# Who bounds the two sides of an expert's gated unit: a transformer block on one NeuronCore

## The chip, the cores and the metric

The kernel runs on one core of one Trainium2 chip. The metric is the device time of one execution in microseconds (us). TensorE (PE in the rows) does matrix products, VectorE (DVE), ScalarE (ACT) and GpSimd (POOL) work element by element, and SyncE (SP) starts most transfers. Each engine runs its own instructions in program order, and engines wait for each other by semaphores.

## The reference

A block with attention and then a mixture of eight experts plus a shared one. `x` has 8 sequences of 256 tokens with 128 features. The attention part has 16 heads of 8 features. The part that matters here:

```python
def swiglu(h):
    g = jnp.minimum(h[..., ::2], LIMIT)          # LIMIT = 7.0
    l = jnp.clip(h[..., 1::2], -LIMIT, LIMIT)
    return g * jax.nn.sigmoid(ALPHA * g) * (l + 1.0)   # ALPHA = 1.702

h1 = jnp.einsum('td,efd->etf', xt, w1) + b1[:, None, :]
h3 = jnp.einsum('td,efd->etf', xt, w3) + b3[:, None, :]
a = swiglu(h1 * h3)
y = jnp.einsum('etf,edf->etd', a, w2) + b2[:, None, :]
routed = jnp.einsum('te,etd->td', cw, y)          # cw: weight of each token's two best experts, else 0
shared = swiglu((xt @ sw1.T + sb1) * (xt @ sw3.T + sb3)) @ sw2.T + sb2
x = x + gb * (routed + shared)
```

## The kernel before

**Stages.** The first half, some 185 us, is attention, software-pipelined over the 8 sequences. The second is the expert stage, to which the change belongs. It goes through 4 chunks (`c`) of 512 tokens and in each through 9 experts (`n`; n = 0 is the shared one): 36 steps, numbered k = 9 c + n. All tiles of a step are 128 features by 512 tokens in fp32.

**One step.** `g` is the gate side, `l` the linear side.

- TensorE (`first_layer`, lines L1167 to L1169): h1 and h3 of the g side, then of the l side, each as three products of split operands; twelve matrix products of 512 columns a step. Each side takes two of six PSUM banks, and a bank pair comes free when VectorE has read it three sides later. Then `second_layer` of the expert three steps back (L1445, an fp32 product, two instructions a step); at the first expert of a chunk the biases come before it (L1440).
- ScalarE: h1 + b1 of the g side (`t1g`, L741), the sigmoid of the step before (`sg`, L774), h1 + b1 of the l side (`t1l`, L749).
- VectorE: `pg` = (h3 + b3) t1g (L1091), the bound of `pg` at 7 in place (L1094), then for the step before X = (pl + 1) X (`weighted`, L1139), then `pl` = (h3 + b3) t1l (L1099) and its clip in place (L1102).
- GpSimd: the product X sg of the step before (`gate`, L546), then X = pg times the routing weights (`expert`, L537), which lie in `cwB`, broadcast to all partitions by a transfer from DRAM. The shared expert has no such product.

`t1g`, `t1l`, `pg`, `pl`, `X`, `sg` and `av` are rings of R = 3 tiles, all cut from one tensor `F`, so rows show every one of them as F.

**Order.** It is written by hand: each engine's loop over k fixes its queue, and `beside(half_step)` puts other work between, at numbers such as RES_BY (the residual of the last sequence), VARC_BY, SCORE_BY, TOP_BY and WEIGHT_BY (VectorE's routing of the fourth chunk, whose attention output is late). GpSimd has three rounds of a Newton iteration (`newton`, lines L469 to L475) beside the steps 11, 12 and 13. The tables of numbers do not change.

Of the kernel before, what the change touches and what calls it, by code (L numbers as in the profile page):

```python
# [25 lines left out]
def block_kernel(nc, x_d, w4_d, cT_d, wmod_d, w13_d, w2_d, b13_d, b2_d, sb2_d, gw_d, gb_d, ident_d, cols_d, rev_d, y_d):  # L26
    fp32, f32r = mybir.dt.float32, mybir.dt.float32r
    ALU, ACT, AX = mybir.AluOpType, mybir.ActivationFunctionType, mybir.AxisListType
    P = 128
# [12 lines left out]
    NX = NE + 1  # L42
    CT = 4
    CW = CT * P
    NC = NT // CT
    ALPHA, LIMIT = 1.702, 7.0
# [34 lines left out]
    DMA = 16  # L81
# [5 lines left out]
    with ctx:  # L87
        def sb(name, shape, dt=fp32):
            return ctx.enter_context(nc.sbuf_tensor(name, shape, dt))

        def sem(name):
            return ctx.enter_context(nc.semaphore(name))
# [26 lines left out]
        cols = sb("cols", [P, 3 + J])  # L119
        rev = sb("rev", [P, NE])  # L120
        zcol = sb("zcol", [P, 1])
        xn = sb("xn", [P, TB, D])
        hf = [sb(f"hf{n}", [P, S]) for n in range(2)]
        hh = [sb(f"hh{n}", [P, S], f32r) for n in range(2)]
# [31 lines left out]
        R = 3  # L156
        t1g, t1l, pg, pl, X, sg, av = [[F[:, R * k + n, :] for n in range(R)] for k in range(7)]
        cwB = sb("cwB", [P, R, CW])
# [111 lines left out]
        cwB_in = [sem(f"cwB_in{n}") for n in range(R)]  # L270
# [4 lines left out]
        pg_ready = sem("pg_ready")  # L275
        gm_ready = sem("gm_ready")
        pl_ready = sem("pl_ready")
        lc_ready = sem("lc_ready")
        sg_ready = sem("sg_ready")
        x_ready = sem("x_ready")  # L280
        yx_ready = sem("yx_ready")
        a_ready = sem("a_ready")
# [11 lines left out]
        def later(value):  # L294

            return not isinstance(value, int) or value > 0
# [3 lines left out]
        def x_before(c, n):  # L300

            return NE * c + (n - R if n >= R else n - R + 1)
# [126 lines left out]
        @block.gpsimd  # L429
        def _(pool):  # L430
            pool.memset(zcol[:], 0.0)
            for n in range(2):
                pool.memset(V[n], 0.0).then_inc(idle_zero, 1)
            pool.wait_ge(idle_zero, 2)
# [28 lines left out]
            def newton(part, n):  # L463

                T = var_tiles[part]
                step = 12 * part + 4 * n
                if n == 0:
                    pool.wait_ge(seed2_done, part + 1)
                pool.tensor_tensor(shift1[:, T], rstd2[:, T], rstd2[:, T], ALU.mult).then_inc(newton2, 1)  # L469
                pool.wait_ge(newton2, step + 1)  # L470
                pool.tensor_tensor(shift1[:, T], shift1[:, T], std2[:, T], ALU.mult).then_inc(newton2, 1)
                pool.wait_ge(newton2, step + 2)
                pool.tensor_scalar(shift1[:, T], shift1[:, T], -0.5, 1.5, ALU.mult, ALU.add).then_inc(newton2, 1)
                pool.wait_ge(newton2, step + 3)
                pool.tensor_tensor(rstd2[:, T], rstd2[:, T], shift1[:, T], ALU.mult).then_inc(newton2, 1)  # L475
                pool.wait_ge(newton2, step + 4)
# [49 lines left out]
                body(b, b % 2)  # L526
            pool.wait_ge(pv_mm, G * NB)

            def expert(c, n):
                r = n % R  # L530
                k = NX * c + n
                if n > 0:
                    pool.wait_ge(gm_ready, k + 1)
                    pool.wait_ge(cwB_in[r], DMA * (len(range(r or R, NX, R)) * c + len(range(r or R, n + 1, R))))
                    if later(k - R + 1):
                        pool.wait_ge(a_ready, k - R + 1)
                    pool.tensor_tensor(X[r], pg[r], cwB[:, r, :], ALU.mult).then_inc(x_ready, 1)  # L537

            def gate(c, n):
                r = n % R  # L540
                k = NX * c + n
                pool.wait_ge(yx_ready, k + 1)
                pool.wait_ge(sg_ready, k + 1)
                if later(k - R + 1):
                    pool.wait_ge(w2_mm, k - R + 1)
                pool.tensor_tensor(av[r], X[r], sg[r], ALU.mult).then_inc(a_ready, 1)  # L546

            for c in range(NC):
                for n in range(NX):
                    if n > 0 or c > 0:  # L550
                        gate(c, n - 1) if n > 0 else gate(c - 1, NX - 1)
                    expert(c, n)
                    for k in range(3):
                        if NX * c + n == NEWTON_BY[k]:
                            newton(2, k)
                    if NX * c + n == NEWTON_BY[-1]:
                        shift2(2)
# [3 lines left out]
        def _(act):  # L561
# [166 lines left out]
            act.wait_ge(w13lo, NX)  # L728
            act.wait_ge(small_in, 6 * DMA)
            act.wait_ge(gb_ready, 1)  # L730

            def chunk(c):
                for n in range(NX):
# [34 lines left out]

            def sigmoid(c, n):
                k = NX * c + n  # L770
                act.wait_ge(gm_ready, k + 1)
                if later(k - R + 1):
                    act.wait_ge(a_ready, k - R + 1)
                act.activation(sg[n % R], pg[n % R], ACT.Sigmoid, scale=ALPHA).then_inc(sg_ready, 1)  # L774
# [17 lines left out]
        def _(dve):  # L792
# [179 lines left out]
            def h2_late_lo(c):  # L972
                dve.wait_ge(h2_late, 2)
                dve.tensor_tensor(H2l[c], hf2[c % 2], H2h[c].bitcast(fp32), ALU.subtract).then_inc(h2l_late, 1)
# [107 lines left out]
            def chunk(c):  # L1082
                for n in range(NX):
                    r = n % R
                    k = NX * c + n
                    dve.wait_ge(t1g_ready, k + 1)
                    if later(k - R + 1):
                        dve.wait_ge(sg_ready, k - R + 1)
                    if later(x_before(c, n)):
                        dve.wait_ge(x_ready, x_before(c, n))  # L1090
                    dve.scalar_tensor_tensor(out=pg[r], in0=bank[2 * ((2 * n) % R) + 1][:], scalar=b13[:, n, 2:3],  # L1091
                                           in1=t1g[r], op0=ALU.add, op1=ALU.mult).then_inc(pg_ready, 1)
                    dve.wait_ge(pg_ready, k + 1)
                    dve.tensor_scalar(pg[r], pg[r], LIMIT, None, ALU.min).then_inc(gm_ready, 1)  # L1094
                    if n > 0 or c > 0:
                        weighted(c, n - 1) if n > 0 else weighted(c - 1, NX - 1)
                    beside(2 * k)
                    dve.wait_ge(t1l_ready, k + 1)
                    dve.scalar_tensor_tensor(out=pl[r], in0=bank[2 * ((2 * n + 1) % R) + 1][:], scalar=b13[:, n, 3:4],  # L1099
                                           in1=t1l[r], op0=ALU.add, op1=ALU.mult).then_inc(pl_ready, 1)  # L1100
                    dve.wait_ge(pl_ready, k + 1)
                    dve.tensor_scalar(pl[r], pl[r], -LIMIT, LIMIT, ALU.max, ALU.min).then_inc(lc_ready, 1)  # L1102
                    if n == FINISH_AT and c > 0:
                        finish(c - 1)
                    beside(2 * k + 1)

            def beside(half_step):

                if half_step == DIV_BY:
                    divided(NB - 1, 0)  # L1110
                    divided(NB - 1, 1)
                if half_step == RES_BY:
                    residual(NB - 1)
                if half_step in ST2_BY:
                    stats2(NB - 2 + ST2_BY.index(half_step))
                if half_step == VARC_BY:
                    variances2(2)
                if half_step == H2L_BY:
                    h2_late_lo(EARLY)
                if half_step == LOG_BY:  # L1120
                    logits_less_max(1, (EARLY,))
                if half_step == SCORE_BY:
                    expert_scores(1)
                if half_step in TOP_BY:
                    top(1, TOP_BY.index(half_step))
                if half_step == WEIGHT_BY:
                    expert_weights(1)

            def weighted(c, n):

                r = n % R
                k = NX * c + n
                dve.wait_ge(lc_ready, k + 1)
                if n > 0:
                    dve.wait_ge(x_ready, NE * c + n)
                else:
                    if later(k - R + 1):
                        dve.wait_ge(a_ready, k - R + 1)
                dve.scalar_tensor_tensor(out=X[r], in0=pl[r], scalar=1.0, in1=X[r] if n > 0 else pg[r],  # L1139
                                       op0=ALU.add, op1=ALU.mult).then_inc(yx_ready, 1)  # L1140

            def finish(c):
# [8 lines left out]
            for c in range(NC):  # L1151
                chunk(c)
            weighted(NC - 1, NX - 1)

            dve.wait_ge(yx_ready, NX * NC)
            dve.wait_ge(sg_ready, NX * NC)
            dve.wait_ge(w2_mm, NX * NC - R)
            dve.tensor_tensor(av[(NX - 1) % R], X[(NX - 1) % R], sg[(NX - 1) % R], ALU.mult)\  # L1158
               .then_inc(last_a_ready, 1)
# [385 lines left out]
```

## Time and profile before

| | |
|---|---|
| median of 3 runs | 355.19 us (347.01, 355.19, 498.02) |
| profiled execution | 346.15 us, of it span 344.3 us |
| busy share of the span | PE 90%, DVE 83%, ACT 62%, POOL 59% |
| granted TensorE clock, mean | 0.973 of full speed |
| second product of step 1 starts | 205.38 us |
| second product of step 34 starts | 333.65 us |

Times in rows are microseconds from the start of the span. The profile shows one execution; its time is 1.85 us above its span. Matrix products are pipelined and their ends are modelled, so the distance from one start to another says more than a duration.

### The profile page before, as it was taken

What the parts mean: (1) busy time and instruction counts of PE and PEld (TensorE: products, weight loads), DVE (VectorE), ACT (ScalarE), POOL (GpSimd) and SP (SyncE); (2) the same over time, 40 slices, a digit from 0 to 9 for tenths busy, and PEclk for the clock granted to TensorE, in tenths of its full rate; (3) what the DMA queues carried; (4) which work ended last, traced back from release to release, by engine and by line L of the source; (5) the groups of instructions that cost most, each with busy time, mean ns of one, the idle gap of its engine ahead of it and who ended that gap; (6) DMA issues with size and microseconds to landing.
All of it is one profiled execution on the core that took longest, in us unless ns stands there. A gap on an engine that the chain in (4) does not pass through costs nothing.

```text
span 344.3 us, 6310 instructions
## 1 busy us (share of the span) xinstructions
PE 308.5 (90%) x1884; PEld 223.2 (65%) x1884; DVE 287.0 (83%) x566; ACT 215.2 (62%) x403; POOL 203.0 (59%) x291
## 2 busy tenths in 40 slices
PE   1696999989999999989989889999999997999973
PEld 1655766777677776757767657776767664776731
DVE  6789786888888888897858489999889999999981
ACT  4636787887878888767655624555475844564531
POOL 2175557574747567588540267648975754757760
PEclk9969999999999999999999989999999999999995
DMA  6810000100000000000000222123222112132300
GB/s 199 304 51 5 3 4 20 47 2 5 4 0 5 2 2 2 2 4 4 5 0 2 94 67 76 34 72 59 63 65 92 49 44 82 44 61 84 100 0 30
DMA packets 9435, 15.39 MB, mean 45 GB/s; under 512 B 3096, under 2 KB 3616, under 8 KB 9280
## 3 DMA queue, kind: packets, MB, share of 16 engines
q1 hardware_dynamic: 9264, 14.80, 14.2%
q8 instruction: 13, 0.21, 0.3%
q10 hardware_dynamic: 144, 0.26, 0.3%
q14 instruction: 14, 0.11, 0.2%
HBM read 13.67 MB, written 1.12 MB: 43 GB/s over the span
## 4 chain that ended last, share of the span: by engine, by line
PE 54%; DVE 21%; issue 9%; POOL 7%; ACT 5%; DMA 3%; POOLq 1%; ACTq 0%; DVEq 0%
PE bank L1261 9%; PE bank L1167 8%; PE bank L1233 7%; PE bank L1169 7%; PE bank L1168 7%; DVE M L875 5%; PE bank L1445 5%; PE bank L1245 5%; POOL F L537 3%; POOL F L546 2%; DVE F L1139 2%; DVE F L1091 2%; DVE F L1099 2%; ACT F L625 1%; PE bank L1293 1%
## 5 line engine op out<-in xcount | busy, mean ns | idle before, releaser
L875 DVE TENSOR_REDUCE M<-bank 128x2 f32<-128x512 f32 x128 | 85.8, 683 | 20.0 <-PE bank L1233 19.6
L625 ACT ACTIVATE F<-bank 128x512 f32<-128x512 f32 x128 | 73.5, 599 | 11.5 <-PE bank L1245 9.7
L546 POOL TENSOR_TENSOR F<-F 128x512 f32<-128x512 f32 x35 | 45.9, 1312 | 56.1 <-DVE F L1139 44.1
L1233 PE MATMUL bank<-Kx,Qst 128*128 128x512 f32 x128 | 59.8, 470 | 7.0 <-DVE M L875 6.4
L741 ACT ACTIVATE F<-bank,b 128x512 f32<-128x512 f32 x36 | 24.8, 689 | 56.1 <-PE bank L1169 56.1
L1245 PE MATMUL bank<-Qst,Kx 128*128 128x256 f32 x256 | 51.9, 285 | 0.1
L1245 PEld LDWEIGHTS bank<-Qst,Kx 128*128 128x128 f32 x256 | 46.9, 189 | 5.9 <-ACT F L625 0.8
L537 POOL TENSOR_TENSOR F<-F,cwB 128x512 f32<-128x512 f32 x32 | 46.2, 1444 | 4.3 <-DMA cwB<-cw_scratch 4.3
L459 POOL TENSOR_SCALAR Kx<-stage,cols 128x256 fp32r<-128x256 f32 x96 | 45.3, 490 | 0.0
L1445 PE MATMUL bank<-F,w 128*128 128x512 f32 x72 | 39.2, 629 | 3.3 <-DVE F L1158 1.8
L456 POOL TENSOR_TENSOR Qst<-stage,zcol 128x256 fp32r<-128x256 f32 x24 | 14.7, 613 | 44.3 <-DVE stage L858 44.3
L1167 PE MATMUL bank<-Kx,w13h 128*128 128x512 f32 x72 | 35.0, 486 | 2.6 <-DVE F L1091 2.5
L1261 PE MATMUL bank<-F,Vb 128*32 128x256 f32 x512 | 34.3, 385 | 2.9 <-ACT F L625 2.9
L1233 PEld LDWEIGHTS bank<-Kx,Qst 128*128 128x128 f32 x128 | 24.9, 194 | 17.1 <-DVE M L875 11.7
L608 ACT ACTIVATE hiS<-bank,cols 128x512 fp32r<-128x512 f32 x32 | 23.5, 733 | 18.2 <-PE bank L1169 15.4
L1167 PE MATMUL bank<-stage,w13h 128*128 128x512 f32 x72 | 34.3, 477 | 0.0
L1102 DVE TENSOR_SCALAR F<-F 128x512 f32<-128x512 f32 x36 | 31.1, 864 | 1.2
L1139 DVE SCALAR_TENSOR_TENSOR F<-F 128x512 f32<-128x512 f32 x36 | 24.6, 683 | 7.0 <-POOL F L537 7.0
L749 ACT ACTIVATE F<-bank,b 128x512 f32<-128x512 f32 x36 | 24.7, 686 | 7.4 <-PE bank L1169 5.9
L1168 PE MATMUL bank<-stage,w13l 128*128 128x512 f32 x72 | 28.5, 395 | 0.0
L1091 DVE SCALAR_TENSOR_TENSOR F<-bank,b,F 128x512 f32<-128x512 f32 x36 | 26.7, 742 | 2.1 <-ACT F L741 1.8
L1169 PE MATMUL bank<-stage,w13h 128*128 128x512 f32 x72 | 28.3, 394 | 0.0
(145 smaller groups left out, 626.3 us busy)
## 6 DMA issues: line engine op xcount, KB each, us to landing
cwB<-cw_scratch SPq DMA_DIRECT2D x32, 256.0 KB, 3.3
F<-in_w SPq DMA_DIRECT2D x1, 2304.0 KB, 11.4
Qst<-mhl SPq DMA_DIRECT2D x64, 4.0 KB
out_y<-ga_b SPq DMA_DIRECT2D x4, 256.0 KB, 3.5
xs<-in_x SPq DMA_DIRECT2D x3, 256.0 KB, 5.6
w<-in_w SPq DMA_DIRECT2D x1, 576.0 KB, 12.3
ga_b<-ga_scratch SPq DMA_DIRECT2D x1, 512.0 KB, 4.6
xs<-in_x ACTq DMA_DIRECT2D x1, 256.0 KB, 3.8
```

The source lines that it names most:

```text
L459: last = pool.tensor_scalar(Kx[:, par, J * g + j, :], stage[:, 1, g, :].bitcast(fp32), cols[:, 3 + j:4 + j], 0.0, ALU.mult, ALU.add)
L537: pool.tensor_tensor(X[r], pg[r], cwB[:, r, :], ALU.mult).then_inc(x_ready, 1)
L546: pool.tensor_tensor(av[r], X[r], sg[r], ALU.mult).then_inc(a_ready, 1)
L625: act.activation(pt[i % PE_RING], bank[ST_BANK + i % 2][:], ACT.Exp, scale=SCALE)\
L875: dve.tensor_reduce(out=M[:, par, i % 2, 2 * (i // 2):2 * (i // 2) + 2], in_=bank[S_BANK + i % 2][:].rearrange("p (a k) -> p a k", a=2), a ...
L1167: pe.matmul(out, hi, rhi, start=True, stop=False)
L1168: pe.matmul(out, lo, rhi, start=False, stop=False)
L1169: return pe.matmul(out, hi, rlo, start=False, stop=True)
L1233: pe.matmul(bank[S_BANK + i % 2][:], Qst[par][:, g, qt * P:(qt + 1) * P], Kx[:, par, 2 * pair:2 * pair + 2, :].rearrange("p a b -> p (a b) ...
L1245: last = pe.matmul(bank[ST_BANK + h % 2][:, k * S:(k + 1) * S], Kx[:, par, h, k * P:(k + 1) * P], Qst[par][:, h // J, :], start=True, stop ...
L1261: last = pe.matmul(bank[PV_BANK][32 * j:32 * j + 32, (g % 2) * S:(g % 2 + 1) * S], V[par][:, k, h, :], pt[h % PE_RING][:, k * S:(k + 1) * ...
L1445: last = pe.matmul(bank[Y_BANK][:], w2[:, n, :], av[n % R], start=False, stop=n == NX - 1)
```

## The change

Three steps of the unit change hands. GpSimd's product of gate and routing weights and VectorE's bound of the gate become one VectorE instruction, min(pg, 7) cwB, written to `X`; for the shared expert it is the bound alone. The clip of the linear side goes from VectorE to GpSimd. The sigmoid now reads the unbounded `pg`, and GpSimd bounds its result in place by sigmoid(1.702 times 7), a per-partition column `top_sig` that ScalarE computes once, ahead of the expert stage; the sigmoid rises with its argument, so the bound may stand behind it as well as ahead of it.

```diff
@@ GpSimd
+            pool.memset(limit[:], LIMIT).then_inc(limit_set, 1)
...
-            def expert(c, n):
-                if n > 0:
-                    pool.wait_ge(gm_ready, k + 1)
-                    pool.wait_ge(cwB_in[r], ...)
-                    pool.tensor_tensor(X[r], pg[r], cwB[:, r, :], ALU.mult).then_inc(x_ready, 1)
+            def clipped(c, n):
+                pool.wait_ge(pl_ready, k + 1)
+                pool.tensor_scalar(pl[r], pl[r], -LIMIT, LIMIT, ALU.max, ALU.min).then_inc(lc_ready, 1)
+            def bounded(c, n):
+                pool.wait_ge(sg_ready, k + 1)
+                pool.tensor_scalar(sg[n % R], sg[n % R], top_sig[:], 1.0, ALU.min, ALU.mult).then_inc(sg_min, 1)
             def gate(c, n):
                 pool.wait_ge(yx_ready, k + 1)
-                pool.wait_ge(sg_ready, k + 1)
+                pool.wait_ge(sg_min, k + 1)
...
                         gate(c, n - 1) if n > 0 else gate(c - 1, NX - 1)
-                    expert(c, n)
+                    bounded(c, n)
+                    clipped(c, n)
@@ ScalarE
+            act.activation(top_sig[:], limit[:], ACT.Sigmoid, scale=ALPHA).then_inc(top_ready, 1)
...
             def sigmoid(c, n):
-                act.wait_ge(gm_ready, k + 1)
+                act.wait_ge(pg_ready, k + 1)
@@ VectorE, one step
-                    dve.wait_ge(pg_ready, k + 1)
-                    dve.tensor_scalar(pg[r], pg[r], LIMIT, None, ALU.min).then_inc(gm_ready, 1)
                     if n > 0 or c > 0:
                         weighted(c, n - 1) if n > 0 else weighted(c - 1, NX - 1)
+                    expert(c, n)
                     beside(2 * k)
...
-                    dve.wait_ge(pl_ready, k + 1)
-                    dve.tensor_scalar(pl[r], pl[r], -LIMIT, LIMIT, ALU.max, ALU.min).then_inc(lc_ready, 1)
...
+            def expert(c, n):
+                dve.wait_ge(pg_ready, k + 1)
+                if later(k - R + 1):
+                    dve.wait_ge(a_ready, k - R + 1)
+                if n == 0:
+                    dve.tensor_scalar(X[r], pg[r], LIMIT, None, ALU.min).then_inc(gm_ready, 1)
+                else:
+                    dve.wait_ge(cwB_in[r], ...)
+                    dve.scalar_tensor_tensor(out=X[r], in0=pg[r], scalar=LIMIT, in1=cwB[:, r, :], op0=ALU.min,
+                                             op1=ALU.mult).then_inc(x_ready, 1)
```

VectorE in the steady part of a chunk, before: two steps. L1091 is `pg`, L1094 its bound, L1139 `weighted` of the step before, L1099 `pl`, L1102 its clip.

```order
L1091 SCALAR_TENSOR_TENSOR F<-bank,b,F 128x512
L1094 TENSOR_SCALAR F<-F 128x512
L1139 SCALAR_TENSOR_TENSOR F<-F 128x512
L1099 SCALAR_TENSOR_TENSOR F<-bank,b,F 128x512
L1102 TENSOR_SCALAR F<-F 128x512
L1091 SCALAR_TENSOR_TENSOR F<-bank,b,F 128x512
L1094 TENSOR_SCALAR F<-F 128x512
L1139 SCALAR_TENSOR_TENSOR F<-F 128x512
```

And in the changed kernel: L1101 is `pg`, L1159 `weighted` of the step before, L1147 the new product, L1108 `pl`.

```order
L1101 SCALAR_TENSOR_TENSOR F<-bank,b,F 128x512
L1159 SCALAR_TENSOR_TENSOR F<-F 128x512
L1147 SCALAR_TENSOR_TENSOR F<-F,cwB 128x512
L1108 SCALAR_TENSOR_TENSOR F<-bank,b,F 128x512
L1101 SCALAR_TENSOR_TENSOR F<-bank,b,F 128x512
L1159 SCALAR_TENSOR_TENSOR F<-F 128x512
L1147 SCALAR_TENSOR_TENSOR F<-F,cwB 128x512
L1108 SCALAR_TENSOR_TENSOR F<-bank,b,F 128x512
```

A step goes from five instructions to four, and the new product stands right behind `weighted`.

GpSimd around the Newton rounds of steps 12 and 13, before: L546 is `gate`, L537 the product with `cwB`.

```order
L546 TENSOR_TENSOR F<-F 128x512
L537 TENSOR_TENSOR F<-F,cwB 128x512
L469 TENSOR_TENSOR shift<-rstd 128x4
L471 TENSOR_TENSOR shift<-shift,std 128x4
L473 TENSOR_SCALAR shift<-shift 128x4
L475 TENSOR_TENSOR rstd<-rstd,shift 128x4
L546 TENSOR_TENSOR F<-F 128x512
L537 TENSOR_TENSOR F<-F,cwB 128x512
```

The same place in the changed kernel: L554 is `gate`, L545 the bound of the sigmoid, L539 the clip.

```order
L554 TENSOR_TENSOR F<-F 128x512
L545 TENSOR_SCALAR F<-F,top_sig 128x512
L539 TENSOR_SCALAR F<-F 128x512
L475 TENSOR_TENSOR shift<-rstd 128x4
L477 TENSOR_TENSOR shift<-shift,std 128x4
L479 TENSOR_SCALAR shift<-shift 128x4
L481 TENSOR_TENSOR rstd<-rstd,shift 128x4
L554 TENSOR_TENSOR F<-F 128x512
L545 TENSOR_SCALAR F<-F,top_sig 128x512
L539 TENSOR_SCALAR F<-F 128x512
```

A two-input instruction has given way to two with one input, and the clip stands last ahead of the next `gate`.

## Rows read from the trace of the kernel before

**Rows 1.** The page, part 1: busy us, share of the span, count of instructions.

```profile
PE 308.5 (90%) x1884; PEld 223.2 (65%) x1884; DVE 287.0 (83%) x566; ACT 215.2 (62%) x403; POOL 203.0 (59%) x291
```

**Rows 2.** One stretch: length, PE, PEld, DVE, ACT, POOL busy, then TensorE's clock.

```profile
292.00:324.00 32.00, 32.00 (x124) 22.43 (x123) 31.38 (x45) 17.27 (x28) 22.91 (x17) 1.00 0.25 68
```

**Rows 3.** The two largest waits of TensorE from 199 us on: total, times, longest.

```profile
PE bank L1440 <- DVE cc L891: 2.6, 1, 2.6
PE bank L1167 <- DVE F L1091: 2.5, 2, 1.9
```

**Rows 4.** Timeline of TensorE, second products: start, duration, instruction.

```profile
205.38 1.02 PE L1445 MATMUL bank<-F,w 128*128 128x512 f32 x2
...
295.93 1.02 PE L1445 MATMUL bank<-F,w 128*128 128x512 f32 x2
299.56 1.02 PE L1445 MATMUL bank<-F,w 128*128 128x512 f32 x2
...
333.65 1.12 PE L1445 MATMUL bank<-F,w 128*128 128x512 f32 x2 [1.53 <-POOL F L546]
```

**Rows 5.** Timeline of VectorE and GpSimd over one step in the steady part.

```profile
255.32 0.68 DVE L1139 SCALAR_TENSOR_TENSOR F<-F 128x512 f32<-128x512 f32 x1
...
256.08 1.27 POOL L546 TENSOR_TENSOR F<-F 128x512 f32<-128x512 f32 x1 [0.96 <-DVE F L1139]
...
256.70 0.94 DVE L1102 TENSOR_SCALAR F<-F 128x512 f32<-128x512 f32 x1
...
257.32 1.48 POOL L537 TENSOR_TENSOR F<-F,cwB 128x512 f32<-128x512 f32 x1
...
257.56 0.74 DVE L1091 SCALAR_TENSOR_TENSOR F<-bank,b,F 128x512 f32<-128x512 f32 x1
...
258.34 0.74 DVE L1094 TENSOR_SCALAR F<-F 128x512 f32<-128x512 f32 x1
...
259.00 0.68 DVE L1139 SCALAR_TENSOR_TENSOR F<-F 128x512 f32<-128x512 f32 x1
...
259.76 1.28 POOL L546 TENSOR_TENSOR F<-F 128x512 f32<-128x512 f32 x1 [0.97 <-DVE F L1139]
```

**Rows 6.** GpSimd's groups by shape: count, busy us, mean ns, idle before them.

```profile
L459 POOL TENSOR_SCALAR Kx<-stage,cols 128x256 fp32r<-128x256 f32 x96 | 45.3, 490 | 0.0
...
L440 POOL TENSOR_SCALAR w13h<-F 128x512 fp32r<-128x512 f32 x9 | 6.4, 710 | 0.0
...
L490 POOL TENSOR_SCALAR hiS<-xs,mv,rstd 128x128 f32<-128x128 f32 x8 | 6.3, 796 | 0.1
...
L496 POOL TENSOR_SCALAR stage<-gaB 128x512 fp32r<-128x512 f32 x2 | 1.3, 638 | 0.1
...
L473 POOL TENSOR_SCALAR shift<-shift 128x4 f32<-128x4 f32 x6 | 1.2, 198 | 0.5
```

**Rows 7.** Timeline: one meeting of VectorE and GpSimd in the attention part.

```profile
75.93 0.50 DVE L846 TENSOR_TENSOR hl<-hf,hh 128x256 fp32r<-128x256 f32 x1 [0.47 <-ACT hh L600]
76.12 0.78 POOL L440 TENSOR_SCALAR w13h<-F 128x512 fp32r<-128x512 f32 x1
```

**Rows 8.** Timeline around the routing of the fourth chunk.

```profile
275.92 1.21 DVE L1003 TENSOR_TENSOR xn<-lg,gbb 128x32 f32<-128x32 f32 x1
...
276.55 1.02 PE L1445 MATMUL bank<-F,w 128*128 128x512 f32 x2
...
292.34 1.02 PE L1445 MATMUL bank<-F,w 128*128 128x512 f32 x2
```

**Rows 9.** Timeline of GpSimd, first and last instruction of a Newton round.

```profile
237.55 0.38 POOL L469 TENSOR_TENSOR shift<-rstd 128x4 f32<-128x4 f32 x1
...
238.90 0.20 POOL L475 TENSOR_TENSOR rstd<-rstd,shift 128x4 f32<-128x4 f32 x1
```

**Rows 10.** Timeline at the start of the expert stage.

```profile
188.20 1.28 ACT L774 ACT_TABLE_LOAD   x1
...
195.87 1.27 POOL L537 TENSOR_TENSOR F<-F,cwB 128x512 f32<-128x512 f32 x1 [4.28 <-DMA cwB<-cw_scratch]
```

More of the change, by code:

```diff
@@ L121, in block_kernel @@
         zcol = sb("zcol", [P, 1])
+        limit = sb("limit", [P, 1])
+        top_sig = sb("top_sig", [P, 1])
         xn = sb("xn", [P, TB, D])
@@ L279, in block_kernel @@
         sg_ready = sem("sg_ready")
+        sg_min = sem("sg_min")
+        limit_set = sem("limit_set")
+        top_ready = sem("top_ready")
         x_ready = sem("x_ready")
@@ L527, in _ @@
             pool.wait_ge(pv_mm, G * NB)
-            def expert(c, n):
+            def clipped(c, n):
                 r = n % R
                 k = NX * c + n
-                if n > 0:
-                    pool.wait_ge(gm_ready, k + 1)
-                    pool.wait_ge(cwB_in[r], DMA * (len(range(r or R, NX, R)) * c + len(range(r or R, n + 1, R))))
-                    if later(k - R + 1):
-                        pool.wait_ge(a_ready, k - R + 1)
-                    pool.tensor_tensor(X[r], pg[r], cwB[:, r, :], ALU.mult).then_inc(x_ready, 1)
+                pool.wait_ge(pl_ready, k + 1)
+                pool.tensor_scalar(pl[r], pl[r], -LIMIT, LIMIT, ALU.max, ALU.min).then_inc(lc_ready, 1)
+            def bounded(c, n):
+                k = NX * c + n
+                pool.wait_ge(sg_ready, k + 1)
+                pool.tensor_scalar(sg[n % R], sg[n % R], top_sig[:], 1.0, ALU.min, ALU.mult).then_inc(sg_min, 1)
             def gate(c, n):
@@ L546, in gate @@
                 pool.tensor_tensor(av[r], X[r], sg[r], ALU.mult).then_inc(a_ready, 1)
+            pool.wait_ge(top_ready, 1)
             for c in range(NC):
@@ L730, in _ @@
             act.wait_ge(gb_ready, 1)
+            act.wait_ge(limit_set, 1)
+            act.activation(top_sig[:], limit[:], ACT.Sigmoid, scale=ALPHA).then_inc(top_ready, 1)
             def chunk(c):
@@ L1088, in chunk @@
                         dve.wait_ge(sg_ready, k - R + 1)
-                    if later(x_before(c, n)):
-                        dve.wait_ge(x_ready, x_before(c, n))
                     dve.scalar_tensor_tensor(out=pg[r], in0=bank[2 * ((2 * n) % R) + 1][:], scalar=b13[:, n, 2:3],
                                            in1=t1g[r], op0=ALU.add, op1=ALU.mult).then_inc(pg_ready, 1)
-                    dve.wait_ge(pg_ready, k + 1)
-                    dve.tensor_scalar(pg[r], pg[r], LIMIT, None, ALU.min).then_inc(gm_ready, 1)
                     if n > 0 or c > 0:
                         weighted(c, n - 1) if n > 0 else weighted(c - 1, NX - 1)
+                    expert(c, n)
                     beside(2 * k)
@@ L1127, in beside @@
                     expert_weights(1)
+            def expert(c, n):
+                r = n % R
+                k = NX * c + n
+                dve.wait_ge(pg_ready, k + 1)
[4 more added lines that the diff above has]
+                else:
+                    dve.wait_ge(cwB_in[r], DMA * (len(range(r or R, NX, R)) * c + len(range(r or R, n + 1, R))))
+                    dve.scalar_tensor_tensor(out=X[r], in0=pg[r], scalar=LIMIT, in1=cwB[:, r, :], op0=ALU.min,
+                                             op1=ALU.mult).then_inc(x_ready, 1)
             def weighted(c, n):
@@ L1136, in weighted @@
                 else:
-                    if later(k - R + 1):
-                        dve.wait_ge(a_ready, k - R + 1)
-                dve.scalar_tensor_tensor(out=X[r], in0=pl[r], scalar=1.0, in1=X[r] if n > 0 else pg[r],
+                    dve.wait_ge(gm_ready, c + 1)
+                dve.scalar_tensor_tensor(out=X[r], in0=pl[r], scalar=1.0, in1=X[r],
                                        op0=ALU.add, op1=ALU.mult).then_inc(yx_ready, 1)
@@ L1155, in _ @@
             dve.wait_ge(yx_ready, NX * NC)
-            dve.wait_ge(sg_ready, NX * NC)
+            dve.wait_ge(sg_min, NX * NC)
             dve.wait_ge(w2_mm, NX * NC - R)
```

## The prediction

> **What bounds the kernel now.** I read the busy shares first: TensorE 90%, VectorE 83%, GpSimd 59% [rows 1]. They are means over two halves, and only the expert stage changes, so I went on with one stretch of it. From 292 to 324 us TensorE is busy 32.00 of 32.00 us at the full clock and VectorE 31.38 [rows 2]. Both look full, so the next view is TensorE's waits: from 199 us on the largest is 2.6 us, once, at the start of the stage, and the next 2.5 us in two waits [rows 3]. The second products, one a step, start 3.63 us apart in the steady part, 295.93 to 299.56 [rows 4]. TensorE hardly waits, so 3.63 us is about what a step's fourteen products cost it, and no relief of VectorE goes below that. Over the whole stage step 1's second product starts at 205.38 and step 34's at 333.65 [rows 4]: 128.27 us for 33 steps, 3.89 each. Of the 0.26 above 3.63 most is other TensorE work (bias products, transposes). The one place with time to win is the routing of the fourth chunk: three steps from 276.55 to 292.34, 15.79 us [rows 8] where three times 3.63 is 10.9; the transposes that lie there cost some 0.6, which leaves about 4.3.
>
> The timeline of VectorE and GpSimd shows a second ring, nearly as long as TensorE's. `weighted` (L1139) starts at 255.32 and again at 259.00, 3.68 later [rows 5]. In between GpSimd runs gate (1.27) and, 0.03 before its end, the product with cwB (1.48), which ends at 258.80; VectorE's bound, issued at 258.34, ends at 259.08, only 0.28 after it, and `weighted` follows. So VectorE's bound had stood still until GpSimd was done. The clip does the same behind gate: issued at 256.70, it ends at 257.64, 0.29 after gate's end at 257.35. These two VectorE instructions and GpSimd's exclude each other. It holds for a VectorE instruction with two inputs in SBUF too: with L846 running from 75.93 to 76.43, GpSimd's L440 issued at 76.12 takes 0.78 [rows 7], where the same kind of copy alone takes 0.62 to 0.64 (L496: 0.638) [rows 6]. `pg` and `pl`, which read one input from PSUM, always take 0.74 [rows 5].
>
> **What the change takes from VectorE.** The bound (0.74 with its wait) and the clip (0.94) go, the new product comes [rows 5]. It is of `weighted`'s kind and shape, so 0.68, of which 0.60 until the next one starts (258.34 + 0.74 overlaps 259.00 by 0.08). VectorE's step is then 0.60 + 0.60 + 0.74 + 0.74 = 2.7 us of 3.7: it stops being full.
>
> **What it does to GpSimd.** Out goes 1.48 (1.27 without the wait for the clip), in come the bound of the sigmoid and the clip, each 128x512 with one SBUF input. No row shows min or max on GpSimd. The nearest in shape, count of inputs and count of operations is L496, 0.638, or 0.62 at best (L440 outside meetings). Nearest but for shape with a column operand is L459: 0.49 for 256 elements [rows 6]; between L473's 0.198 at 4 elements and 0.638 at 512, a plain copy of 256 would be 0.42, so the column costs some 0.07. I take 0.63 for the clip and 0.71 for the sigmoid's bound, 0.60 and 0.79 being the ends if operation and meeting cost nothing or as much as in rows 7; L490, at 0.796 for 128 elements, is the far upper end, and gets a rival of its own.
>
> **What it does to the ring.** This is the term that decides. `weighted`(k) needs the clip of k, now on GpSimd; gate(k) needs `weighted`(k); and GpSimd runs gate(k), bound(k+1), clip(k+1) in this order, so the next `weighted` needs all three. The wait that the change adds is thus VectorE's at `weighted` for GpSimd's clip, with the new product, `pl` and, over `pl`, TensorE's banks queued behind it. The new product starts 0.60 after `weighted`, before gate can (0.08 after its end, 259.68 to 259.76 [rows 5]), and has two SBUF inputs, so gate stands still until it ends, 1.28 after `weighted` began. Gate then ends 1.16 later, as L537 did behind the clip (257.64 to 258.80 [rows 5]). The ring: 0.60 + 0.68 + 1.16 - 0.03 + 0.71 - 0.03 + 0.63 + 0.08 = 3.80 us a step. TensorE's 3.63 lies 0.17 under it. `pl` ends some 1.95 after `weighted` begins and `pg` 2.7, so the clip (from 3.0) finds its input, and both banks are free in time; no other ring is longer.
>
> Here the trace speaks as a rule of the Trainium skill does ("Perfetto Trace Analysis", section on optimizing Scalar/DVE operations): as GpSimd and VectorE share an SBUF port, moving work between those two may not help. By that rule alone the sum would be no change; the trace agrees, with the 0.28 and 0.29 above.
>
> **The sum, against the profiled 346.15 us.** 33 steps at 3.80 are 125.4. The shared expert's step has a plain bound (some 0.25 shorter) in place of the product, three times: -0.75. TensorE's bias products and transposes now fall into its 0.17 of slack and into the banks already free, so I charge nothing; without that cover they are the 0.26 a step named above, in all 8. VectorE's routing of the fourth chunk has about 1.0 us of VectorE's slack a step, but some of its small instructions have two SBUF inputs and stand behind GpSimd (L1003: 1.21 for 32 elements [rows 8]), which keeps `pl` and so the clip waiting: I keep 3 of the 4.3. Residual and variances: 0.7. The three Newton rounds on GpSimd, 1.55 us each (237.55 to 239.10 [rows 9]), lie between clip and gate, where 1.36 us (0.60 + 0.68 + 0.08) are covered, but VectorE's two-input pair holds them off there: some 0.8 over, three times, is 2.5. Together 125.4 - 0.75 + 3 + 0.7 + 2.5 = 130.85, or +2.6 on 128.27.
>
> Ahead of that, VectorE now waits for the first cwB ahead of step 1's `pl`; before, GpSimd waited for it until 195.87 [rows 10]. Against it, ScalarE's table load, 1.28 us at 188.20 in front of the copy that leads to cwB [rows 10], moves ahead of the stage. The two cancel within about 1 us. At the end the last clip and bound stand behind gate of step 34: some +0.4. The forecast is 346.15 + 3.0 = 349. The median of the three runs shown, 355.19, lies between runs of 347.01 and 498.02; the profiled time is near the lowest, and I predict on its footing. The case's own range: both ends of GpSimd's prices are (0.60 + 0.60) and (0.79 + 0.79) against 1.34, a ring of 3.66 to 4.04, -4.6 to +8: 344 to 357.
>
> **Rivals.** (a) GpSimd's gate is not held by the new product, or the product slips elsewhere. The ring is then 0.68 + 0.08 + 1.27 - 0.03 + 0.71 - 0.03 + 0.63 + 0.08 = 3.39, TensorE's 3.63 bounds everything, and the routing's 4.3 and some smaller stalls go: 341. Against it speak the 0.28, 0.29 and 0.78 of rows 5 and 7.
>
> (b) Min and max are slow on GpSimd. The only row there whose operations are not a multiply and an add is L490, a subtract and a multiply with two columns: 0.796 for 128 elements [rows 6]. Less 0.20 of floor and 0.14 for two columns that is 3.6 ns an element, against 0.86 for L496. At that price each new instruction takes some 2.0 us, the ring is 2.46 + 4.1 = 6.5 and the time 346 + 34 x 2.7 = 438; half-way, at 1.2 each, 2.46 + 2.4 = 4.9 and 386. This is the mechanism on the slower side; it decides from 0.83 each, where the ring passes 4.1 and the time 2% over before. For it: L490. Against it: L490 may be slow by its two columns.
> A rule of the Trainium skill bears on this ("GPSIMD Engine Reference", section on elementwise cycle accounting): with at most two operations an element costs 1.03 cycles. Worked out for 512 elements at 1.2 GHz that is an estimate of 0.44 us and the floor on top; L496 agrees, L490 does not, and by the rule this rival would fall away.
>
> (c) Holding each other off costs more than counted: routing, Newton rounds and residual stand behind each other twice, 8 to 14 us: 360.
>
> **How the numbers follow.** Forecast 55%, (a) 12%, (b) 25% (half of it below 400 us), (c) 8%. The range 341 to 382 takes in the forecast, most of (a), (c) and the mild part of (b); the forecast's own range is 344 to 357. A measurement here tells about 2% from no change, so faster is under 339.2 and slower over 353.1. Faster 5%: the tail of (a). Slower 45%: (b), (c) and the upper end of the forecast, 12%. Within 2%: 50%.
>
> **What would show it.** Right: GpSimd's one-input instructions near 0.63 and 0.71, `weighted` starting some 3.8 us apart with its idle time ended by the clip, gate at about 1.85 instead of 1.28, VectorE some 1 us idle a step, TensorE waiting 0.1 to 0.2 a step. Wrong: GpSimd's two at over 0.85, gate at 1.28, or steps of 3.63.

## The result, and the profile after

The changed kernel takes 437.06 us, the median of four runs (432.77 to 439.97); the kernel before takes 351.67 in the runs beside it (347.01, 348.15, 355.19, 498.02). The ratio is 1.253, 95% interval 1.235 to 1.272, slower by a quarter; it is taken over the fast runs alone, 432.77, 436.19 and 437.93 against 347.01 and 348.15, as the others lie over 1.5% above the fastest of their kernel. The profiled execution is one of 432.77 us with a span of 431.0. The time lies outside the predicted range (341 to 382) and close to 438, the price that rival (b) gave.

The whole difference is in the expert stage. The page's groups by line, for GpSimd and for `weighted` (L1159):

```profile
L1159 DVE SCALAR_TENSOR_TENSOR F<-F 128x512 f32<-128x512 f32 x36 | 24.9, 692 | 127.7 <-POOL F L539 127.7
...
L545 POOL TENSOR_SCALAR F<-F,top_sig 128x512 f32<-128x512 f32 x36 | 73.1, 2030 | 10.5 <-ACT F L786 10.5
...
L554 POOL TENSOR_TENSOR F<-F 128x512 f32<-128x512 f32 x35 | 55.4, 1582 | 26.1 <-DVE F L1159 25.9
L539 POOL TENSOR_SCALAR F<-F 128x512 f32<-128x512 f32 x36 | 69.3, 1925 | 2.9
```

The bound of the sigmoid (L545) costs 2.03 us and the clip (L539) 1.925, where the forecast had 0.71 and 0.63. The 2.03 is a mean over bounds that VectorE held off (up to 2.43) and others; the plain one takes 2.00. VectorE idles 127.7 us ahead of `weighted`, all of it ended by the clip: the wait that the prediction named. The same stretch as in [rows 2], 292 to 324 us, has TensorE busy 22.80 of 32 us instead of all of it, VectorE 14.76 instead of 31.38, GpSimd 27.56 instead of 22.91, and TensorE's clock falls to 0.89 of full speed while it waits:

```profile
292.00:324.00 32.00, 22.80 (x75) 15.29 (x75) 14.76 (x23) 13.51 (x23) 27.56 (x16) 0.89 0.17 41
```

The largest wait of TensorE from 199 us on, to be held against [rows 3], is 55.6 us for `pl` (L1108), which stands in VectorE's queue behind the blocked `weighted`.

```profile
PE bank L1187 <- DVE F L1108: 55.6, 27, 4.2
```

One turn of the ring in the timeline answers to [rows 5]:

```profile
299.35 0.69 DVE L1159 SCALAR_TENSOR_TENSOR F<-F 128x512 f32<-128x512 f32 x1 [3.83 <-POOL F L539]
...
299.95 0.68 DVE L1147 SCALAR_TENSOR_TENSOR F<-F,cwB 128x512 f32<-128x512 f32 x1
300.12 1.65 POOL L554 TENSOR_TENSOR F<-F 128x512 f32<-128x512 f32 x1 [0.81 <-DVE F L1159]
...
301.76 2.00 POOL L545 TENSOR_SCALAR F<-F,top_sig 128x512 f32<-128x512 f32 x1
...
303.84 1.93 POOL L539 TENSOR_SCALAR F<-F 128x512 f32<-128x512 f32 x1
...
305.80 0.69 DVE L1159 SCALAR_TENSOR_TENSOR F<-F 128x512 f32<-128x512 f32 x1 [3.84 <-POOL F L539]
```

From 299.35 to 305.80 is 6.45 us, and apart from the two prices every piece is within 0.11 us of the one forecast: the product starts 0.60 after `weighted`, gate takes 1.65 which fits standing still until the product is done, and bound and clip follow one behind the other, with 0.08 between them where 0.03 of overlap was forecast.

The second products answer to [rows 4]: step 1 at 208.38, step 34 at 417.79, 209.41 us for 33 steps where it was 128.27. That is +81.1; +3.0 comes ahead of step 1 and +2.6 behind step 34, together the 86.7 us between the spans.

```profile
208.38 1.02 PE L1465 MATMUL bank<-F,w 128*128 128x512 f32 x2
...
417.79 2.07 PE L1465 MATMUL bank<-F,w 128*128 128x512 f32 x2 [5.31 <-POOL F L554]
```

### The profile page after: what moved, and what is told of

Read it like the earlier page. It is cut to its first block and busy times, and to the rows that moved or that the text cites. A ratio compares the mean times of both kernels' runs of the same rounds, so it can differ in the third digit from the quotient of the medians.

```text
span 431.0 us, 6319 instructions
## 1 busy us (share of the span) xinstructions
PE 334.3 (78%) x1884; PEld 236.0 (55%) x1884; DVE 257.2 (60%) x530; ACT 215.0 (50%) x404; POOL 309.9 (72%) x332
## 5 line engine op out<-in xcount | busy, mean ns | idle before, releaser
L1159 DVE SCALAR_TENSOR_TENSOR F<-F 128x512 f32<-128x512 f32 x36 | 24.9, 692 | 127.7 <-POOL F L539 127.7
L753 ACT ACTIVATE F<-bank,b 128x512 f32<-128x512 f32 x36 | 24.8, 688 | 123.9 <-PE bank L1189 123.9
L545 POOL TENSOR_SCALAR F<-F,top_sig 128x512 f32<-128x512 f32 x36 | 73.1, 2030 | 10.5 <-ACT F L786 10.5
L554 POOL TENSOR_TENSOR F<-F 128x512 f32<-128x512 f32 x35 | 55.4, 1582 | 26.1 <-DVE F L1159 25.9
L539 POOL TENSOR_SCALAR F<-F 128x512 f32<-128x512 f32 x36 | 69.3, 1925 | 2.9
L1187 PE MATMUL bank<-Kx,w13h 128*128 128x512 f32 x72 | 35.4, 491 | 32.3 <-DVE F L1108 32.1
L1187 PE MATMUL bank<-stage,w13h 128*128 128x512 f32 x72 | 34.5, 479 | 26.4 <-DVE F L1108 26.4
L1187 PEld LDWEIGHTS bank<-Kx,w13h 128*128 128x128 f32 x72 | 16.1, 223 | 48.6 <-DVE F L1108 38.7
L1187 PEld LDWEIGHTS bank<-stage,w13h 128*128 128x128 f32 x72 | 15.5, 215 | 39.9 <-DVE F L1108 34.3
L1189 PE MATMUL bank<-Kx,w13h 128*128 128x512 f32 x72 | 32.6, 452 | 0.0
L1188 PE MATMUL bank<-Kx,w13l 128*128 128x512 f32 x72 | 32.5, 451 | 0.0
```

Source lines behind the costliest of these rows:

```text
L539: pool.tensor_scalar(pl[r], pl[r], -LIMIT, LIMIT, ALU.max, ALU.min).then_inc(lc_ready, 1)
L545: pool.tensor_scalar(sg[n % R], sg[n % R], top_sig[:], 1.0, ALU.min, ALU.mult).then_inc(sg_min, 1)
L1187: pe.matmul(out, hi, rhi, start=True, stop=False)
L1189: return pe.matmul(out, hi, rlo, start=False, stop=True)
```

## The experiments

Eight kernels ran in two groups, each group on one chip beside the kernel before (347.61 and 348.03 us in the medians there). Lines are those of the kernel in question.

### A list of GpSimd's prices

```diff
             (the kernel before, at the end of GpSimd's program; three of thirteen)
+            pool.wait_ge(yo_ready, NC)
+            pool.tensor_scalar(F[:, 2, :], F[:, 0, :], -LIMIT, LIMIT, ALU.max, ALU.min)
+            pool.tensor_scalar(F[:, 9, :], F[:, 0, :], 1.0, 0.0, ALU.add, ALU.mult)
+            pool.tensor_scalar(F[:, 12, :], F[:, 0, :], 1.0, 1.0, ALU.subtract, ALU.mult)
...
```

> The kernel before, with thirteen GpSimd instructions added behind everything else, when VectorE is done and nothing can hold them; their results are not used. It is a list of prices. Theory A (only the pair multiply then add has a fast path on GpSimd, everything else costs some 3.4 to 3.6 ns an element): max/min on 512, 256 and 128 elements takes some 1.95, 1.1 and 0.65 us, min/mult 1.95, and subtract/mult and add/mult the same; mult/add 0.62, with a column 0.69. Theory B (min and max are slow as such): pairs with min or max 1.95, subtract/mult and add/mult 0.62. Rival C (the two instructions of the changed kernel are slow because VectorE holds them or because they work in place): all of them 0.6 to 0.7 here.

The timeline of GpSimd, all thirteen, with no other compute engine at work:

```profile
342.62 0.62 POOL L560 TENSOR_SCALAR F<-F 128x512 f32<-128x512 f32 x1 [6.62 <-DVE ga_b L1162]
343.32 1.93 POOL L562 TENSOR_SCALAR F<-F 128x512 f32<-128x512 f32 x1
345.31 1.06 POOL L563 TENSOR_SCALAR F<-F 128x256 f32<-128x256 f32 x1
346.44 0.64 POOL L564 TENSOR_SCALAR F<-F 128x128 f32<-128x128 f32 x1
347.15 2.00 POOL L565 TENSOR_SCALAR F<-F,cols 128x512 f32<-128x512 f32 x1
349.22 1.92 POOL L566 TENSOR_SCALAR F<-F 128x512 f32<-128x512 f32 x1
351.22 0.69 POOL L567 TENSOR_SCALAR F<-F,cols 128x512 f32<-128x512 f32 x1
351.90 2.08 POOL L568 TENSOR_SCALAR F<-F,mv,rstd 128x512 f32<-128x512 f32 x1
353.95 0.62 POOL L569 TENSOR_SCALAR F<-F 128x512 f32<-128x512 f32 x1
354.63 1.94 POOL L570 TENSOR_SCALAR F<-F 128x512 f32<-128x512 f32 x1
356.64 1.26 POOL L571 TENSOR_TENSOR F<-F 128x512 f32<-128x512 f32 x1
357.87 1.93 POOL L572 TENSOR_SCALAR F<-F 128x512 f32<-128x512 f32 x1
359.76 0.30 POOL L573 TENSOR_SCALAR F<-F 128x128 f32<-128x128 f32 x1
```

In order: multiply/add 0.62; max/min on 512, 256 and 128 elements 1.93, 1.06, 0.64; min with a column, then multiply 2.00; min/multiply 1.92; multiply with a column, then add 0.69; subtract/multiply with two columns 2.08; add/multiply 0.62; multiply/min 1.94; a two-input product 1.26; subtract/multiply 1.93; multiply/add on 128 elements 0.30. Rival C is out: alone and not in place they are as slow as in the changed kernel. Theory B is out too, as subtract is no faster than min. Theory A holds but for one entry, add/multiply, which is fast. So the list shows two prices: 0.62 for add and multiply in either order, 1.93 for the pairs with min, max or subtract; between 256 and 512 elements the slow one grows by (1.93 - 1.06)/256 = 3.4 ns an element, the fast one between 128 and 512 by 0.83. A column adds 0.07 to 0.08 in both. So L490 in [rows 6] was slow by its subtract, and its two columns cost no more than some 0.15.

### Both operations made cheap

```diff
-pool.tensor_scalar(pl[r], pl[r], -LIMIT, LIMIT, ALU.max, ALU.min)
+pool.tensor_scalar(pl[r], pl[r], 1.0, 0.0, ALU.mult, ALU.add)
-pool.tensor_scalar(sg[n % R], sg[n % R], top_sig[:], 1.0, ALU.min, ALU.mult)
+pool.tensor_scalar(sg[n % R], sg[n % R], 1.0, 0.0, ALU.mult, ALU.add)
```

> The changed kernel with the operations of GpSimd's two new instructions replaced by a multiply by 1 and an add of 0, on the same tiles, with the same waits and in the same order: the clip of the linear side and the bound of the sigmoid are left out. If the price of the operations is the whole miss, the ring is 0.60 + 0.68 + 1.16 - 0.03 + 0.63 + 0.63 and hops, 3.7 to 3.8 us a step, and the time 346 to 352. If the new waits and the shared port cost more than the forecast said, it stays above 357, and GpSimd's two instructions show over 0.8 us.

345.74 us (10 runs), ratio to before 0.994, interval 0.991 to 0.997. `weighted` starts 3.64 us apart:

```profile
258.77 0.69 DVE L1159 SCALAR_TENSOR_TENSOR F<-F 128x512 f32<-128x512 f32 x1 [1.03 <-POOL F L539]
259.38 0.69 DVE L1147 SCALAR_TENSOR_TENSOR F<-F,cwB 128x512 f32<-128x512 f32 x1
259.55 1.65 POOL L554 TENSOR_TENSOR F<-F 128x512 f32<-128x512 f32 x1 [0.81 <-DVE F L1159]
...
261.18 0.61 POOL L545 TENSOR_SCALAR F<-F 128x512 f32<-128x512 f32 x1
261.76 0.61 POOL L539 TENSOR_SCALAR F<-F 128x512 f32<-128x512 f32 x1
262.41 0.69 DVE L1159 SCALAR_TENSOR_TENSOR F<-F 128x512 f32<-128x512 f32 x1 [1.02 <-POOL F L539]
```

With the same waits, the same order and the same number of instructions, the 25% are gone. Without the high price of the two operations the rest of the change costs nothing; that the price costs a quarter, and not less, is the work of the ring, as the next experiments show. The time is just below the 346 to 352 that were expected. The rest of the forecast was some 4 us too high: it had +3.0, and the profiled execution here is 1.5 below the one before (344.67 against 346.15). The ring is 3.64 and not 3.80, as the column's 0.07 is absent here and the hops are shorter (the clip's end to `weighted` 0.04, not 0.08).

### Only the clip made cheap

```diff
-pool.tensor_scalar(pl[r], pl[r], -LIMIT, LIMIT, ALU.max, ALU.min)
+pool.tensor_scalar(pl[r], pl[r], 1.0, 0.0, ALU.mult, ALU.add)
```

> The changed kernel with only the clip of the linear side on GpSimd replaced by a multiply by 1 and an add of 0 (the clip is left out). The ring falls by the difference of one instruction, 1.93 to 0.63, from 6.45 to 5.15 us a step, and the time by some 34 x 1.3 = 44 us, to about 390. If GpSimd were not in a closed ring with VectorE, the gain would be smaller than the instruction's.

384.15 us (one run), and `weighted` starts 5.02 apart in the steady part, where some 390 and 5.15 were expected. Step by step, 6.45, 5.02, 3.64: 1.43 for the clip (of it 1.31 its price and some 0.1 the gap ahead of it, from 303.76 to 303.84 in the changed kernel) and 1.38 for the bound. What GpSimd's instruction costs is paid in full in every step, as in a closed ring.

### The product ahead of `weighted`

```diff
@@ on top of the kernel with both operations cheap; VectorE
+                    expert(c, n)
                     if n > 0 or c > 0:
                         weighted(c, n - 1) if n > 0 else weighted(c - 1, NX - 1)
-                    expert(c, n)
```

> As the kernel with both operations replaced (clip and bound left out), and VectorE's new product goes ahead of weighted instead of behind it. Theory (the product holds GpSimd's gate off by its two SBUF inputs): gate falls from about 1.64 to 1.27 us and its start stands 0.08 after weighted's end, so the ring is 0.68 + 0.08 + 1.27 + 0.63 + 0.63 and hops, some 3.4 us; TensorE's 3.63 then bounds and the time is 339 to 343. Rival (the position of the product does not matter, gate waits for something else): same time as with the order unchanged, and gate at 1.6.

346.8 us (10 runs, one of them 743.17), ratio to before 0.997 (0.994 to 1.001), where 339 to 343 were expected. Gate falls to 1.29 as theory said, but nothing is won: `weighted` still starts 3.71 us apart. The timeline shows where it went:

```profile
257.28 0.69 DVE L1159 SCALAR_TENSOR_TENSOR F<-F 128x512 f32<-128x512 f32 x1 [0.52 <-POOL F L539]
...
258.06 1.29 POOL L554 TENSOR_TENSOR F<-F 128x512 f32<-128x512 f32 x1 [0.81 <-DVE F L1159]
...
259.31 0.62 POOL L545 TENSOR_SCALAR F<-F 128x512 f32<-128x512 f32 x1
259.33 1.14 DVE L1147 SCALAR_TENSOR_TENSOR F<-F,cwB 128x512 f32<-128x512 f32 x1
259.90 1.06 POOL L539 TENSOR_SCALAR F<-F 128x512 f32<-128x512 f32 x1
260.99 0.69 DVE L1159 SCALAR_TENSOR_TENSOR F<-F 128x512 f32<-128x512 f32 x1 [0.52 <-POOL F L539]
```

The product now stands still behind the bound (1.14 for 0.68) and then holds the clip off (1.06 for 0.62). In both places it meets a GpSimd instruction. Rival (a), a ring of 3.39, did not come about in either order of VectorE's pair.

### The clip back on VectorE

```diff
@@ VectorE, behind pl
+                    dve.wait_ge(pl_ready, k + 1)
+                    dve.tensor_scalar(pl[r], pl[r], -LIMIT, LIMIT, ALU.max, ALU.min).then_inc(lc_ready, 1)
@@ GpSimd
-                    clipped(c, n)
```

> The changed kernel with the clip of the linear side back on VectorE, in place behind pl as in the kernel before; GpSimd keeps the slow bound of the sigmoid and gate. If the closed ring through VectorE's weighted is what makes the steps long, taking the clip out of it leaves GpSimd's own 2.0 + 1.6 and VectorE's instructions that exclude it, some 4.0 to 4.4 us a step, and 360 to 372 us. If only the sum of GpSimd's instructions counted (3.6 us), TensorE would bound and it would be 346.

351.89 us (one run). From step 22 to step 26 TensorE's second products start 3.62 to 3.63 us apart, as in the kernel before:

```profile
295.77 1.02 PE L1466 MATMUL bank<-F,w 128*128 128x512 f32 x2
299.39 1.02 PE L1466 MATMUL bank<-F,w 128*128 128x512 f32 x2
```

So in the steady steps TensorE bounds again, which is what the second expectation said, though its 346 was not reached; the first, 4.0 to 4.4 a step and 360 to 372, was missed altogether. From step 1 to step 34 it loses 5.7 us, above all between steps 12 and 13 (5.74 for 4.06) and between 32 and 34 (5.89 for 3.41, as the first layers run out). At the first of the two the Newton rounds finish late behind GpSimd's long bounds: ScalarE waits 3.51 us for their result and TensorE 1.46 for ScalarE. One 2 us instruction on GpSimd is bearable as long as `weighted` does not wait for it. VectorE's two-input instructions were not held off, as the first expectation had them:

```profile
299.01 1.02 DVE L1110 TENSOR_SCALAR F<-F 128x512 f32<-128x512 f32 x1
299.73 2.16 POOL L545 TENSOR_SCALAR F<-F,top_sig 128x512 f32<-128x512 f32 x1
...
300.61 0.68 DVE L1160 SCALAR_TENSOR_TENSOR F<-F 128x512 f32<-128x512 f32 x1
301.21 0.68 DVE L1148 SCALAR_TENSOR_TENSOR F<-F,cwB 128x512 f32<-128x512 f32 x1
...
302.03 1.29 POOL L554 TENSOR_TENSOR F<-F 128x512 f32<-128x512 f32 x1
```

`weighted` and the product run at their full speed inside the bound of the sigmoid. The last section returns to this.

### The clip ahead of the bound on GpSimd

```diff
-                    bounded(c, n)
                     clipped(c, n)
+                    bounded(c, n)
```

> The changed kernel with the clip of a step ahead of the bound of its sigmoid on GpSimd; nothing is left out. Theory of the semaphores alone: weighted waits only for the clip and can run beside the bound, the ring is GpSimd's 1.6 + 1.93 + 2.0 and hops, 5.6 us a step, and the time near 405. Theory of the shared port: weighted has two inputs in SBUF and is issued when the bound already runs, so it stands still until the bound ends; the step stays near 6.4 us and the time near 433, and weighted shows some 2.5 us instead of 0.69.

436.29 us (one run), steps of 6.54 to 6.55: no gain, near the time that the theory of the port gave (433), but not by its mechanism. `weighted` shows 0.69 and not 2.5; it starts first and holds the bound off.

```profile
310.37 1.93 POOL L539 TENSOR_SCALAR F<-F 128x512 f32<-128x512 f32 x1
312.33 0.69 DVE L1159 SCALAR_TENSOR_TENSOR F<-F 128x512 f32<-128x512 f32 x1 [3.95 <-POOL F L539]
312.39 3.02 POOL L545 TENSOR_SCALAR F<-F,top_sig 128x512 f32<-128x512 f32 x1
312.94 0.68 DVE L1147 SCALAR_TENSOR_TENSOR F<-F,cwB 128x512 f32<-128x512 f32 x1
...
318.87 0.69 DVE L1159 SCALAR_TENSOR_TENSOR F<-F 128x512 f32<-128x512 f32 x1 [2.60 <-POOL F L539]
```

The bound takes 3.02: its own 2.00, and 1.02 more while `weighted` and the product go first. In the changed kernel that time lies elsewhere: 0.81 of idling for `weighted` and 0.38 in gate (1.65 for 1.27).

### Without the bound of the sigmoid

```diff
@@ on top of the kernel with the clip back on VectorE; GpSimd
-                    bounded(c, n)
...
-                pool.wait_ge(sg_min, k + 1)
+                pool.wait_ge(sg_ready, k + 1)
```

> As clip_back, and the bound of the sigmoid is left out: the sigmoid of the unbounded gate is used (it differs from the bounded one by less than 7e-6, since the sigmoid of 11.9 is 0.99999). GpSimd keeps gate alone, so it holds the port for 1.27 us of a step, VectorE needs 3.0 to 3.2 us. TensorE bounds the steady steps at 3.63 as before; what is left to win are the steps with other VectorE work. Forecast 341 to 345 against 347.6 before. Rival: the stretch of the routing is bound by something else than VectorE and GpSimd's load, as in the kernel with both operations replaced, and it stays at 345 to 347.

339.38 us (6 runs), ratio to before 0.976 (0.972 to 0.981): faster by 2.4%, though the interval still takes in 2%. GpSimd has gate alone. The second products of steps 19 to 22, the routing of the fourth chunk, which lay from 276.55 to 292.34 before [rows 8]:

```profile
275.98 1.02 PE L1465 MATMUL bank<-F,w 128*128 128x512 f32 x2
...
288.47 1.02 PE L1465 MATMUL bank<-F,w 128*128 128x512 f32 x2
```

12.49 us in place of 15.79 are 3.3 of the 7.2 between the spans (344.3 to 337.1). The rest is spread over the stage, 1.4 more, and the tail behind the second product of step 34, 8.0 in place of 10.65, 2.6.

### The bound on ScalarE

```diff
@@ on top of the kernel without the bound; ScalarE
-act.activation(sg[n % R], pg[n % R], ACT.Sigmoid, scale=ALPHA).then_inc(sg_ready, 1)
+act.activation(sg[n % R], pg[n % R], ACT.Relu, bias=limit[:], scale=-1.0).then_inc(sg_min, 1)
+act.wait_ge(sg_min, k + 1)
+act.activation(sg[n % R], sg[n % R], ACT.Sigmoid, bias=top_in[:], scale=-ALPHA).then_inc(sg_ready, 1)
```

> As no_bound, but with the bound kept, on ScalarE: r = relu(7 - pg), then sigmoid(1.702 (7 - r)), two instructions in place of one. ScalarE goes from 2.0 to some 2.7 us a step, under TensorE's 3.63, and nobody waits for the sigmoid but gate. Same time as no_bound within 1 us. Rival: the second instruction comes ahead of t1l in ScalarE's queue and delays pl by 0.62 us a step, which shows as TensorE waiting for pl and 348 or more.

340.92 us (6 runs), ratio to before 0.980 (0.975 to 0.984). This version keeps every part of the computation and is faster than both kernels, though this interval takes in 2% too. The added instruction takes 0.71 us on an engine that is busy 71% of the span with it. The median is 1.5 us above that without the bound, a little more than forecast. In the profiled executions the spans differ by 2.5, and 2.1 of it lies ahead of step 1 (its second product starts at 207.57 and 205.46), where VectorE waits for the first `cwB` until 196.93 and 194.83; steps 1 to 34 take 123.90 and 123.60.

## Why the prediction was wrong

- **What bounds the kernel** was read rightly: TensorE at 3.63 a step, a ring between VectorE and GpSimd just beside it, and some 4 us to win in the routing of the fourth chunk. The version without the bound won 3.3 there.
- **VectorE's saving** came as forecast: its step is four instructions of 0.69 to 0.74, and it idles. In this kernel it was worth nothing.
- **The step that failed** is the price of GpSimd's two new instructions, "0.63 for the clip and 0.71 for the sigmoid's bound". They measured 1.925 and 2.03. The row had been chosen by shape and number of inputs (L496, a copy by multiply and add); the operation decides. L490 was the one row with another operation, and the text saw that it stood at 3.6 ns an element, but held that its two columns might be the reason and gave this case 25%. The list shows 3.4 ns an element and columns that cost 0.07 to 0.08.
- **Rival (b)** had the mechanism, and its 438 is near the median of 437.06, in part by luck. It was worked out on the profiled 346.15, and the profiled execution took 432.77. The half-way price of 386 starts from the forecast of 349, the 438 from 346; on one footing it would be 441.
- **The ring** held in its pieces. With the measured prices the prediction's formula gives 2.46 + 2.03 + 1.93 = 6.42 against 6.45. With cheap operations it gave 3.72 to 3.80 against 3.64.
- **Gate held off by the product** was right (1.65 for 1.27). The 1.85 among the signs was a slip: by the sum's own pieces gate, issued 0.76 after `weighted`, ends 2.44 after it, so 1.68.
- **Start and end** had been put at 0 and +0.4; they measured +3.0 and +2.6. The parts were not taken apart. Slow instructions alone do not make the +3.0: with the clip ahead of the bound, both slow, the second product of step 1 starts at 205.31, as before the change. With both cheap, start and end measured +0.9 and -1.6.
- **Newton rounds and routing.** The three Newton rounds were sized nearly right: `weighted` starts 7.31, 7.31 and 7.74 apart there instead of 6.45, 3.0 together for the 2.5 forecast. Of the routing's 4.3 us the forecast had let 1.3 go. In the kernel with cheap operations steps 19 to 22 take 14.88 us for 15.79, so 0.9 went, while the way from step 17 to 18 grew by 0.4. Small two-input instructions still stood behind GpSimd's there (L1015 0.54 and L1025 0.61, where they take 0.19 alone).

```profile
277.21 1.02 PE L1465 MATMUL bank<-F,w 128*128 128x512 f32 x2
...
292.09 1.02 PE L1465 MATMUL bank<-F,w 128*128 128x512 f32 x2
```

- **The range** was stretched to 382 for the mild part of rival (b), and did not reach even its half-way price of 386. Nothing in the trace spoke for a half-way price; with L490 the choice was between 0.7 and 2.0, and the range belonged at both or the chances had to be put so that one was left out.

## What to carry to other kernels

Price an instruction by a row with the same engine and the same operation before shape and inputs; if the only row with a different operation is out of line, that row is the warning. Before work moves to another engine, follow the ring that it closes: on GpSimd the clip was paid for in every step because VectorE waited for it, while with the equally slow bound alone the kernel took 352 us in place of 437. And a third engine, here ScalarE, took the bound for 1.5 us in all, and for next to nothing in the steps.

## What the runs showed of the hardware

**Two prices on GpSimd.** One-input instructions with two operations on 512 fp32 elements take 0.62 us for add and multiply and 1.93 for pairs with min, max or subtract, with the same fixed part of 0.20. By the Trainium skill ("GPSIMD Engine Reference", section on elementwise cycle accounting) an element costs 1.03 cycles for at most two operations, at 1.2 GHz an estimate of 0.86 ns. That fits the first, 0.83 ns, and not the second, 3.4 ns; the measurement decides.

**How long GpSimd holds VectorE off.** It is not the length of its instruction. In the kernel with the clip back on VectorE, 20 of VectorE's two-input instructions were issued from 0.63 to 1.55 us into a bound of the sigmoid and took their plain 0.67 to 0.69 (four more, in bounds that had themselves just been held off by `weighted`, took 1.10); so did in-place clips, 0.43, issued from 1.00 to 1.87 us into one. In the kernel with only the clip cheap, a small two-input instruction issued 0.10 after the bound's start ended 0.73 after it, and one issued at 0.32 also at 0.73:

```profile
299.73 1.99 POOL L545 TENSOR_SCALAR F<-F,top_sig 128x512 f32<-128x512 f32 x1
299.83 0.63 DVE L1015 TENSOR_TENSOR xn<-lg,gbb 128x32 f32<-128x32 f32 x1
...
305.46 1.99 POOL L545 TENSOR_SCALAR F<-F,top_sig 128x512 f32<-128x512 f32 x1
305.56 0.19 DVE L1024 TENSOR_REDUCE r<-xn 128x4 f32<-128x32 f32 x1
305.78 0.41 DVE L1025 TENSOR_TENSOR xn<-xn,r 128x32 f32<-128x32 f32 x1
```

Such an instruction takes 0.19 alone, so the 2 us instruction lets VectorE go about 0.54 us after its start. The cheap one of 0.62 holds for about as long: in the kernel with the product ahead of `weighted`, the product issued 0.02 after its start took 1.14 for 0.68, so it was let go after 0.48. The Trainium skill ("SBUF — State Buffer", who interferes with whom) has the shared pair held for the whole instruction; the two-input products of [rows 5] agree, VectorE's one-input instructions ending 0.28 and 0.29 behind their end, and the slow one-input instruction does not; there the measurement decides. Why it lets go so early no run shows. The other way round the whole pair goes first: issued 0.06 after `weighted`, the bound is delayed by 1.02, and the pair ends 1.23 after the bound's issue.
